# Phase 2: transposes three segments behind, down products in pairs, silu on the gate product alone; phase 1: norm ahead of Abs, Q stores ahead of loads

## What was changed

In phase 2 the transposes of hidden segment m follow the gate and up products of segment m + 3 and not m + 2; ScalarE copies them out accordingly, into four buffers in place of three. The gate product has a semaphore of its own (`gt`), on which silu waits; the gate bank is reused once silu has read it, the up bank once the product has. The six down products of a tile now all come behind the gate and up products of the next tile (two after segment 0, two after segment 1, one each after 2 and 3). The first half of the mix, its copies, the silu of the down product, the two halves of the projection, the update and the next tile's x transposes take other places in the programs. In phase 1 ScalarE does a tile's normalisation ahead of the weight's Abs, and the queue on SyncE issues the Q stores ahead of the next weight load.

```diff
@@ -257,8 +257,6 @@
                 for s in range(NSLOT):
                     g, sp = divmod(s, 12)
                     w = task_of(s)
-                    if w is not None:
-                        load_w(w + 4)
                     if task_of(s - 1) is not None:
                         store_wd(task_of(s - 1))
                     if tile_of(s - 1) is not None and tile_of(s - 1) + 2 < NT:
@@ -268,6 +266,8 @@
                             n = 8 * a + b
                             e.wait_ge(q_up, n + 1)
                             e.dma_start(out=qT_d[a, :, b, :], in_=qst[:, n % 3, :]).then_inc(q_st[n % 3], 16)
+                    if w is not None:
+                        load_w(w + 4)
                     if sp == 1:
                         e.wait_ge(x_ev, GT * (g + 1))
                         e.dma_start(out=xnT_d[:, :, 512 * g:512 * g + 512], in_=xnT[:, g % 2]).then_inc(xnT_st[g % 2], 16)
@@ -537,10 +537,10 @@
                     if task_of(s - 1) is not None:
                         evac_w(task_of(s - 1))
                     w = task_of(s)
+                    if tile_of(s - 1) is not None:
+                        norm(tile_of(s - 1))
                     if w is not None and w + 1 < NW:
                         absolute(w + 1)
-                    if tile_of(s - 1) is not None:
-                        norm(tile_of(s - 1))
                     if sp == 8 and (g + 1) % (ST // GT) == 0:
                         keep((g + 1) // (ST // GT) - 1)
                 leave(NSLOT - 1)
@@ -665,7 +665,7 @@
         hs = sb("hs", [P, 4, 512])
         zz = sb("zz", [P, 2, 512], BF16)
         hq = sb("hq", [P, 3, 512], BF16)
-        hqT = sb("hqT", [P, 3, 4, P], BF16)
+        hqT = sb("hqT", [P, 4, 4, P], BF16)
         gs = sb("gs", [P, D], BF16)
         qT = sb("qT", [P, KC, P], BF16)
         xr = sb("xr", [P, KC, P + 4], BF16)
@@ -698,6 +698,7 @@
         edge = sem("edge")
         diag_up = sem("diag_up")
         xnrm = sem("xnrm")
+        gt = sem("gt")
         gu = sem("gu")
         silu = sem("silu")
         hid = sem("hid")
@@ -827,7 +828,7 @@
             bound(0)
             for n in range(NJ):
                 kind, j, k = jobs[n]
-                if kind == "h" and k == 3 and j:
+                if kind == "h" and k == 4 and j:
                     finish(j - 1)
                 output(n)
                 for m, (je, c) in enumerate(edges):
@@ -847,6 +848,7 @@
                 if kind == "h":
                     m = NSEG * j + k
                     e.wait_ge(silu, m + 1)
+                    e.wait_ge(gu, m + 1)
                     e.tensor_tensor(src, src, psH[m % 2][:, 0:w], ALU.mult).then_inc(hid, 1)
                     e.wait_ge(hid, m + 1)
                 else:
@@ -929,7 +931,7 @@
                         attend(j - 1, 1)
                     if k == 2 and j == 0:
                         bias_row()
-                    if k == 3 and j:
+                    if k == 4 and j:
                         update(j - 1)
                     if k == 5:
                         attend(j, 0)
@@ -954,7 +956,7 @@
             def gate(j, k):
                 m = NSEG * j + k
                 w = SEG[k][1]
-                e.wait_ge(gu, m + 1)
+                e.wait_ge(gt, m + 1)
                 if m >= 4:
                     e.wait_ge(quant, job["h", (m - 4) // NSEG, (m - 4) % NSEG] + 1)
                 e.activation(hs[:, m % 4, 0:w], psG[m % 2][:, 0:w], AF.Silu).then_inc(silu, 1)
@@ -962,9 +964,9 @@
             def evac_h(j, k):
                 m = NSEG * j + k
                 e.wait_ge(h_T, m + 1)
-                if m >= 3:
-                    e.wait_ge(down, m - 2)
-                e.activation(hqT[:, m % 3, 0:SEG[k][1] // P, :], psT[:, 0:SEG[k][1] // P, :],
+                if m >= 4:
+                    e.wait_ge(down, m - 3)
+                e.activation(hqT[:, m % 4, 0:SEG[k][1] // P, :], psT[:, 0:SEG[k][1] // P, :],
                              AF.Copy).then_inc(h_ev, 1)
 
             def evac_x(j):
@@ -994,27 +996,26 @@
                 for k in range(NSEG):
                     gate(j, k)
 
-                    m = NSEG * j + k - 2
-                    if k == 2 and j:
-                        evac_a(j - 1, 0)
+                    m = NSEG * j + k - 3
                     if m >= 0:
                         evac_h(m // NSEG, m % NSEG)
                     if k == 2 and j:
+                        evac_a(j - 1, 0)
+                    if k == 3 and j:
+                        gate_down(j - 1)
                         evac_a(j - 1, 1)
+                    if k == 4 and j + 1 < NT:
+                        evac_x(j + 1)
                     absolute(job["h", j, k])
                     if k == 0 and j + 1 < NT:
                         norm(j + 1)
-                    if k == 2 and j:
-                        gate_down(j - 1)
                     if k in (1, 2) and j + 1 < NT:
                         absolute(job["x", j + 1, k - 1])
-                    if k == 4 and j + 1 < NT:
-                        evac_x(j + 1)
-            evac_h(NT - 1, NSEG - 2)
-            evac_h(NT - 1, NSEG - 1)
+            for k in (3, 4, 5):
+                evac_h(NT - 1, k)
             evac_a(NT - 1, 0)
+            gate_down(NT - 1)
             evac_a(NT - 1, 1)
-            gate_down(NT - 1)
 
         def tensor2(e):
             def gate_up(j, k):
@@ -1023,10 +1024,13 @@
                 if k == 0:
                     e.wait_ge(xq_ev, j + 1)
                 if m >= 2:
+                    e.wait_ge(silu, m - 1)
+                for kc in range(KC):
+                    mm = e.matmul(psG[m % 2][:, 0:w], xqT[:, j % 2, kc, :], wgT[:, kc, s0:s0 + w],
+                                  start=(kc == 0), stop=(kc == KC - 1))
+                mm.then_inc(gt, 1)
+                if m >= 2:
                     e.wait_ge(hid, m - 1)
-                for kc in range(KC):
-                    e.matmul(psG[m % 2][:, 0:w], xqT[:, j % 2, kc, :], wgT[:, kc, s0:s0 + w],
-                             start=(kc == 0), stop=(kc == KC - 1))
                 for kc in range(KC):
                     mm = e.matmul(psH[m % 2][:, 0:w], xqT[:, j % 2, kc, :], wuT[:, kc, s0:s0 + w],
                                   start=(kc == 0), stop=(kc == KC - 1))
@@ -1038,7 +1042,7 @@
                 e.wait_ge(quant, job["h", j, k] + 1)
                 if m:
                     e.wait_ge(h_ev, m)
-                if k == 3 and j + 1 < NT:
+                if k == 2 and j + 1 < NT:
                     e.wait_ge(xq_ev, j + 2)
                 for c in range(SEG[k][1] // P):
                     t = e.transpose(psT[:, c, :], hq[:, m % 3, c * P:(c + 1) * P], ident[:])
@@ -1047,7 +1051,7 @@
             def turn_x(j):
                 e.wait_ge(quant, job["x", j, 1] + 1)
                 if j:
-                    e.wait_ge(h_ev, NSEG * (j - 1) + 3)
+                    e.wait_ge(h_ev, NSEG * (j - 1) + 2)
                 for c in range(KC):
                     t = e.transpose(psT[:, c, :], xq[:, c * P:(c + 1) * P], ident[:])
                 t.then_inc(xq_T, 1)
@@ -1067,7 +1071,7 @@
                 for c in range(SEG[k][1] // P):
                     gk = SEG[k][0] // P + c
                     for h in range(2):
-                        mm = e.matmul(psD[:, 512 * h:512 * h + 512], hqT[:, m % 3, c, :],
+                        mm = e.matmul(psD[:, 512 * h:512 * h + 512], hqT[:, m % 4, c, :],
                                       wdT[:, gk, 512 * h:512 * h + 512],
                                       start=(gk == 0), stop=(gk == DC - 1))
                 mm.then_inc(down, 1)
@@ -1104,16 +1108,16 @@
                                       start=False, stop=(t == 2))
                 mm.then_inc(mix, 1)
 
-            def project(j):
-                e.wait_ge(g_up, j + 1)
-                e.wait_ge(xam_up, 2 * (j + 1))
-                if j == 0:
-                    e.wait_ge(bp_in, 32)
-                for h in range(2):
-                    cs = slice(512 * h, 512 * h + 512)
-                    for kc in range(KC):
-                        e.matmul(psD[:, cs], xam[:, kc, :], wP[:, kc, cs], start=(kc == 0), stop=False)
-                    e.matmul(psD[:, cs], ones[:], bpr[:, cs], start=False, stop=True).then_inc(prj, 1)
+            def project(j, h):
+                if h == 0:
+                    e.wait_ge(g_up, j + 1)
+                    e.wait_ge(xam_up, 2 * (j + 1))
+                    if j == 0:
+                        e.wait_ge(bp_in, 32)
+                cs = slice(512 * h, 512 * h + 512)
+                for kc in range(KC):
+                    e.matmul(psD[:, cs], xam[:, kc, :], wP[:, kc, cs], start=(kc == 0), stop=False)
+                e.matmul(psD[:, cs], ones[:], bpr[:, cs], start=False, stop=True).then_inc(prj, 1)
 
             def bias_sum():
                 e.wait_ge(wp_in, 16)
@@ -1128,47 +1132,54 @@
             for j in range(NT):
                 gate_up(j, 0)
                 if j:
```

(94 more changed lines are left out.)

## The program it belongs to

```python
xn = layernorm(x)                       # x: (16, 2048, 1024) f32, no gain or bias
# attention branch: 16 heads of 64
q = elu(xn @ Wq.T) + 1; k = elu(xn @ Wk.T) + 1; v = xn @ Wv.T
kv_state = einsum('bhnd,bhne->bhde', k, v); k_state = k.sum(axis=2)
attn = (q @ kv_state) / maximum(q . k_state, 1e-6)
local = xn[t-1]*conv_w[:,0] + xn[t]*conv_w[:,1] + xn[t+1]*conv_w[:,2] + conv_b
s = (attn + local) @ Wp.T + bp
# FFN branch: fp4(.) takes blocks of 16, scale = max|.|/6, and rounds to the FP4 grid
gate = fp4(xn) @ fp4(w_gate).T          # 1024 -> 2816
y    = fp4(xn) @ fp4(w_up).T
h    = silu(gate) * y
g    = silu(fp4(h) @ fp4(w_down).T)     # 2816 -> 1024
out  = x + s * g
```

## Where the time went without the edit

| what | value |
|---|---|
| time before, median of 3 | 2062.61 us (2062.13 to 2063.96) |
| the profiled execution's own time | 2068.18 us |
| its span (slowest core) | 2066.6 us (all cores 2060.3 to 2066.6) |
| granted TensorE clock, mean of the slowest core | 0.95 |
| busy share of the span | PE 83%, VectorE 74%, ScalarE 38%, GpSimd 31% |
| stretch 60 to 410 us (phase 1) | PE busy 274.83 us, VectorE 266.65 us, clock 0.89 |
| stretch 910 to 1410 us (phase 2) | PE busy 443.45 us, VectorE 386.05 us, clock 0.98 |
| stretch 1410 to 1910 us (phase 2) | PE busy 444.24 us, VectorE 385.95 us, clock 0.98 |
| largest groups of the chain that ended last | VectorE 29%, PE 18%, issue 12% |

### One profiled run, no edit

One profiled execution on the slowest core, in us unless ns is written; L12 is line 12 of the kernel. 1 busy time (PEld: TensorE's weight loads), 2 busy tenths in 40 slices (PEclk: granted clock), 3 DMA queues, 4 the chain that ended last, 5 costly groups with the idle time before them and its releaser, 6 DMA issues.

```text
span 2066.6 us, 33471 instructions; the slowest of 8 cores (2060.3 to 2066.6 us)
## 1 busy us (share of the span) xinstructions
PE 1715.3 (83%) x10016; PEld 859.2 (42%) x10016; DVE 1530.9 (74%) x2712; ACT 794.4 (38%) x1202; POOL 643.5 (31%) x522
## 2 busy tenths in 40 slices
PE   1688778888885588889888888888988889888897
PEld 1234334334332244444444444444444444444444
DVE  6578777877883577777777777777777777777774
ACT  3355445545543233333333333333333333333332
POOL 5344444544542122222222222222222222222222
PEclk9799889999997799999999999999999999999999
DMA  9644343444335311112111121111111111111211
GB/s 201 144 137 123 103 134 113 130 129 122 107 92 154 79 42 47 47 42 72 43 47 47 50 64 46 43 47 53 61 47 47 42 55 59 47 47 42 72 32 42
DMA packets 147762, 157.49 MB, mean 76 GB/s; under 512 B 95617, under 2 KB 116097, under 8 KB 147330
## 3 DMA queue, kind: packets, MB, share of 16 engines
q1 hardware_dynamic: 140162, 146.95, 24.1%
q0 software_dynamic: 7424, 8.40, 2.8%
HBM read 124.40 MB, written 39.32 MB: 79 GB/s over the span
## 4 chain that ended last, share of the span: by engine, by line
DVE 29%; PE 18%; issue 12%; ACT 4%; POOL 3%; SPq 2%; DVEq 1%; ACTq 0%; DMA 0%; POOLq 0%
DVE bsc L856 6%; PE psG L1028 5%; PE psH L1031 5%; DVE hs L850 4%; DVE hs L871 4%; DVE bsc L859 3%; DVE brs L862 3%; PE psD L1070 3%; DVE hs L873 3%; ACT hs L960 3%; POOL hq L803 3%; PE psD L1115 2%; SPq L768 1%; DVE hs L864 1%; DVE xf L871 1%
## 5 line engine op out<-in xcount | busy, mean ns | idle before, releaser
L803 POOL TENSOR_TENSOR hq<-hs,bsc 128x512 bf16<-128x512 f32 x192 | 189.0, 984 | 836.9 <-DVE hs L873 836.9
L1070 PE MATMUL psD<-wdT,hqT 128*128 128x512 bf16 x1408 | 338.0, 381 | 24.3 <-DVE upd L898 24.3
L1028 PE MATMUL psG<-wgT,xqT 128*128 128x512 bf16 (+1 forms) x1536 | 348.7, 371 | 1.3 <-ACT xqT L974 1.3
L1031 PE MATMUL psH<-wuT,xqT 128*128 128x512 bf16 (+1 forms) x1536 | 335.8, 361 | 0.0
L952 ACT ACTIVATE zz<-hs 128x512 bf16<-128x512 f32 x192 | 114.2, 595 | 447.8 <-DVE hs L864 446.8
L850 DVE TENSOR_TENSOR hs<-hs,psH 128x512 f32<-128x512 f32 x192 | 123.4, 643 | 173.1 <-ACT hs L960 173.1
L1028 PEld LDWEIGHTS psG<-wgT,xqT 128*128 128x128 bf16 x1536 | 153.0, 101 | 164.1 <-issue 18.0
L1031 PEld LDWEIGHTS psH<-wuT,xqT 128*128 128x128 bf16 x1536 | 150.5, 98 | 154.5 <-issue 0.8
L309 POOL TENSOR_TENSOR ws<-ws,brs 128x1024 f32<-128x1024 f32 (+1 forms) x68 | 131.2, 1930 | 203.2 <-DVE ws L403 195.8
L1070 PEld LDWEIGHTS psD<-wdT,hqT 128*128 128x128 bf16 x1408 | 128.7, 98 | 150.4 <-issue 29.8
L960 ACT ACTIVATE hs<-psG 128x512 f32<-128x512 f32 x192 | 106.1, 552 | 174.0 <-PE psH L1031 168.8
(11 more groups left out here) (92 smaller groups left out, 2597.4 us busy)
## 6 DMA issues: line engine op xcount, KB each, us to landing
x_sb<-x SPq DMA_DIRECT2D x32, 512.0 KB, 5.2
xf<-x SPq DMA_DIRECT2D x32, 512.0 KB, 4.4
xres<-x SPq DMA_DIRECT2D x32, 512.0 KB, 3.6
out<-xres SPq DMA_DIRECT2D x64, 256.0 KB, 2.1
ws<-wg SPq DMA_DIRECT2D x22, 512.0 KB, 4.2
ws<-wu SPq DMA_DIRECT2D x22, 512.0 KB, 4.2
ws<-wd SPq DMA_DIRECT2D x16, 512.0 KB, 4.2
xnT_d<-xnT SPq DMA_DIRECT2D x8, 1024.0 KB, 8.2
```

What stands on the lines that cost most here:

```text
L803: e.tensor_tensor(dst.rearrange("p (b k) -> p b k", k=16), source(n).rearrange("p (b k) -> p b k", k=16), bsc2[:, n % 4, 0:nb].unsqueeze(2 ...
L1028: e.matmul(psG[m % 2][:, 0:w], xqT[:, j % 2, kc, :], wgT[:, kc, s0:s0 + w], start=(kc == 0), stop=(kc == KC - 1))
L1031: mm = e.matmul(psH[m % 2][:, 0:w], xqT[:, j % 2, kc, :], wuT[:, kc, s0:s0 + w], start=(kc == 0), stop=(kc == KC - 1))
L1070: mm = e.matmul(psD[:, 512 * h:512 * h + 512], hqT[:, m % 3, c, :], wdT[:, gk, 512 * h:512 * h + 512], start=(gk == 0), stop=(gk == DC - 1))
```

## On the chip

The edit saved 4.5% of the run time.

The changed kernel takes 1970.03 us (median of 4 runs, 1969.0 to 1972.53), the kernel before took 2063.07 us beside it (2062.13 to 2063.96). The ratio is 0.9547, with a 95% interval of 0.9534 to 0.9559: 93 us less, well clear of the noise.

A forecast was written before the change was run, and what follows sets the result against it. TensorE and VectorE, each needing about 38.3 us a tile and holding each other up, were taken to bound phase 2. 2062.6 us less 102 (phase 2) and 20 (phase 1) gave about 1941 us, range 1905 to 2000.

The forecast's parts named there:

- Both engines need about 38.3 us a tile, and their waits for each other make the rest: Phase 2: TensorE and VectorE each need about 38.3 us of a 43.0 us tile, taking turns in holding the other up.
- About 39.8 us a tile, 102 us from phase 2: Phase 2: all four waits shrink, a tile takes about 39.8 us, not the floor; 3.2 us x 32 = 102 us less.
- Silu starts 1.7 us earlier and takes VectorE's wait away: Phase 2: silu starts when the gate product ends, about 1.7 us earlier, acting on VectorE's 83.8 us wait (4.7 a tile).
- A later first down product and an earlier mix copy: Phase 2: these act on TensorE's waits of 12.8 us for the update and 30.3 us for the mix copy in 17.9 tiles.
- About 20 us from phase 1: Phase 1: of TensorE's 66.1 us wait for normalised tiles and VectorE's 45.8 us for Q stores, only about 20 us gained.
- the discount: Phase 1: only about 20 us of the waits is counted as gain, as VectorE and GpSimd chain the weights.
- ScalarE has time for the normalisation while GpSimd works: Phase 1: normalisation moves into ScalarE's waits for GpSimd's product, 111.7 us in all, so it costs little.
- A denser TensorE may get less clock: Phase 2: clock 0.98 with TensorE 89% busy; a denser TensorE may get less, so the range reaches far up.
- The way to the other side: ScalarE's copies of next x and mix precede an Abs; VectorE waits, net loss 2 us a tile, about 2100 us; slower: 0.05.

## Review

### Why the prediction was right, and which of its terms were wrong

The prediction was 1941 us with a range of 1905 to 2000 us; 1970.03 us was measured. The direction and the range held, and both terms of the sum were mis-sized, in opposite directions: phase 2 gave 49 us and not 102, phase 1 gave 47 us and not 20. That the range held was in part luck: with only the 20 us expected of phase 1 the time would have been about 1997 us.

**The main cause of the 93 us.** Half of it is phase 2, where each tile went from 43.03 to 41.38 us (51.1 us in 31 periods), and half phase 1, which ended 46.7 us earlier. In phase 2 most of it is the third segment of distance between a segment's products and its transposes: with the transposes alone put back to two segments behind, all else as changed, a tile took 42.63 us and the kernel 2016.72 us, 47 us more, and TensorE again waited 2.3 us a tile for quantised h. In phase 1 it is both moves: the normalisation ahead of the weight's Abs alone let phase 2 begin 17.1 us earlier, the Q stores ahead of the weight load alone 18.5 us.

**Both engines need about 38.3 us a tile, and their waits for each other make the rest: held, to a few tenths.** The prediction read this from the period less the waits. After the change TensorE's waits are 3.1 us a tile and VectorE's 3.0, and 41.38 less either is again 38.3 to 38.4 us. (The period holds a first tile of 53 us; where the waits were read, a tile takes 42.7 us before and 41.1 us after, which puts both needs at about 38 us.) The Trainium skill, Perfetto Trace Analysis, section Identifying the Most-Contended Engine, would have the most-contended engine optimized first, by occupancy, and for TensorE by MFU or the busy share of its weight loads. Neither engine's own work was made less here. VectorE was busy for 77% and TensorE for 89% of a stretch of phase 2 before, and they had the same need, because VectorE's short gaps between dependent instructions are no busy time. The page's next section, Optimization Strategy, asks for the gaps and what ends them; that is what this trace rewarded.

**About 39.8 us a tile, 102 us from phase 2: this step failed; it was 41.38 us and, with the tail, 49 us.** The waits for quantised h, the mix's first copy and the update did go, but the prediction counted the old waits and did not look for the wait that the new order makes. TensorE now reaches the x transposes before x is quantised: VectorE finishes the second half of x only behind the grid rounding of segment 2 and the front of segment 3, and GpSimd needs 1.06 us more. TensorE waits 2.0 us a tile there. What that cost is the clock and not the 2 us: in 12 of 16 tiles the projection half behind the wait took 2.9 to 3.6 us instead of 1.89, and tiles with such a half took 41.18 us on average, tiles without one 40.05 us, with the wait in both. With the x transposes moved behind the second projection half the wait and nearly all slow halves vanished, the granted clock went to 1.00, and a tile took 40.50 us. So 0.9 us of the missing 1.6 is the lower clock behind this wait. The remaining 0.7 us a tile is open: TensorE then still waited 2.9 us a tile, mainly for VectorE's work on the attention and for the mix copy, and a chain of waits points to the next x load, queued behind the output store, which no run separated.

**Silu starts 1.7 us earlier and takes VectorE's wait away: failed.** VectorE's waits for silu only turned into waits for the up product, which it multiplies silu by and has to wait for in any case; so the most to be had was the 0.6 us that silu itself takes. Put back behind both products in the changed kernel, silu left the time where it was (ratio 0.9546 against 0.9547). By the tiles that is a balance of two effects: with early silu tiles of like clock were 0.3 to 0.5 us shorter, and the projection ran slow more often (154.6 us against 141.6 us over the kernel). No run holds the clock fixed, so this split is read and not tested. Alone on the kernel before, early silu gave 17 us.

**A later first down product and an earlier mix copy: the waits went, the time did not follow.** All of the phase 2 change except the third segment of distance is worth 0.40 us a tile, less than early silu alone gave (0.60), as the two waits it removes (2.4 us a tile before) are replaced by the one for quantised x (2.1 us).

**About 20 us from phase 1: too small by half; it was 46.7 us.** The reason given for the discount, that VectorE and GpSimd chain the weights, did not hold it back: VectorE itself was stopped by the Q stores, 45.8 us in all, and got 30.2 us of that back. That ScalarE has time for the normalisation while GpSimd works held: its wait for GpSimd fell from 111.7 to 92.0 us. Why both parts give 40 to 47 us together and 35.6 us in sum is open; the granted clock of that stretch also rose, from 0.90 to 0.96.

**A denser TensorE may get less clock: the clock did cost time, but not by density.** The changed kernel's clock in phase 2 fell from 0.98 to 0.97 and 0.96, at one place, behind a 2.0 us standstill. With that wait gone TensorE was as busy, for 92% of the time, and had 1.00. The kernel before lost clock too, at another place: behind its wait of 1.7 us for the mix copy. Its mix and gate matmuls together took 25 us more than in the changed kernel with the transposes put back to two segments, which has no such wait (449.5 against 424.1 us). That the kernel with the x transposes behind the projection spreads more, 1945.6 to 1971.6 us, was not explained: in the run of 1971.6 us two cores took 1966 and 1970 us at mean clocks of 0.952 and 0.954, and two others of the same die 1943 and 1948 us at 0.949 and 0.947.

**The way to the other side**, that ScalarE's fixed order stops VectorE at each copy, did not come about: in 17.4 tiles VectorE waited for no Abs, and 6.6 us for silu.

### What to carry to other kernels

When two engines alternate, estimate each one's need (period less its own waits): it tells how far the tile is from what the larger need allows. Do not subtract the old waits from the time. Lay the new order out once, with the start of every consumer against the end of its producer, and the next wait shows itself; here it was the transposes of x. Try one more stage of distance as well as moving single instructions: with the moved parts in place it was worth 1.25 us of 1.65. When two kernels are compared, compare the clock too: silu put back looked free because the slow halves were fewer. Tiles of one run, sorted by what they met, can tell a cost from slack without another run. In a queue that runs in order, look at what a store waits for and what a load behind it then waits for.

### What the runs showed of the hardware that was not expected

A standstill of TensorE of 2.04 us, in a stretch in which it was over 90% busy, was mostly followed by matmuls at half rate. Of the 16 tiles of the changed kernel between 1203 and 1821 us, 15 had it (2.04 to 2.21 us), and in 12 of these the projection half behind it took 2.9 to 3.6 us. It is not the length of the wait alone: before the half that started at 1533.80 us the wait was 2.04 us as well, and the half took 1.89 us. Three kernels had the same instructions at that place and about the same wait (2.0 to 2.1 us): 22 to 24 halves (over 2.3 us) were slow on each core of the changed kernel, 12 to 14 with silu put back behind both products and 11 to 13 with the transposes put back to two segments. What decides it is open.

The kernel before shows it too, in some of its tiles, behind a wait of 1.7 us for the mix copy. First the wait and the matmuls behind it, then the busy times and clock of the stretch:

```profile
1298.97 0.27 PE L1101 MATMUL psA<-ident,att 128*128 128x128 bf16 x1 [1.68 <-ACT xam L980]
1299.03 0.53 PE L1103 MATMUL psA<-xr,diag 128*128 128x128 bf16 x3
```

```profile
1299.00:1303.00 4.00, 4.00 (x24) 2.56 (x25) 3.41 (x8) 2.24 (x4) 0.73 (x1) 0.59 0.12 24
```

A tile earlier, at 1256.30 us, the same three matmuls behind the same wait (1.69 us) took 0.33 us.

In the slow half of the changed kernel at 1410.25 us the weight loads followed each other every 0.43 us:

```profile
1410.54 0.15 PEld L1119 LDWEIGHTS psD<-wP,xam 128*128 128x128 bf16 x1 [0.19 <-issue]
...
1410.96 0.15 PEld L1119 LDWEIGHTS psD<-wP,xam 128*128 128x128 bf16 x1 [0.28 <-issue]
...
1411.39 0.15 PEld L1119 LDWEIGHTS psD<-wP,xam 128*128 128x128 bf16 x1 [0.27 <-issue]
```

The Trainium skill, TensorE: Matmul & The Clock Gate, section "Wait — 56ns, not 53.3ns?", gives 426.7 ns from start to start at 512 columns and 1.2 GHz. The trace agrees, with 0.42 to 0.43 us.
